# Attention values and softmax sums taken with the exponentials as the stationary operand

### What is the reference?

```python
x = L0_attn_x                                   # (2, 8192, 1024) float32
# attention on the layer-normed x: 16 heads of 64, keys = queries = values
xh = _layernorm(x).reshape(B, T, 16, 64)
x_centered = xh - jnp.mean(xh, axis=1, keepdims=True)
corr = jnp.einsum('bthd,bThd->bhtT', x_centered, x_centered)
corr = jax.nn.softmax(corr, axis=-1)
x = x + jnp.einsum('bhtT,bThd->bthd', corr, xh).reshape(B, T, D)
# feed-forward 1024 -> 4096 -> 1024, operands rounded to small float formats (q)
h = relu(q(einsum('bsd,hd->bsh', q(z, 4, 3), q(w1, 4, 3)) + q(b1, 4, 3), 5, 10))   # z = _layernorm(x)
y = q(einsum('bsh,dh->bsd', q(h, 4, 3), q(w2, 4, 3)) + q(b2, 4, 3), 5, 10)
x = x + where(keep, y / 0.8, 0)                 # keep: a fixed random mask
```

### Which lines change?

- `values` swaps the operands. The exponentials of 128 keys x 128 queries are stationary, and 65 columns move: the 64 value columns of a head and a column of ones. Four blocks of 128 queries and two heads make 8 matmuls a tile, into `nv[0]` and `nv[1]` (one PSUM bank for each head, queries on partitions). The column of ones gives the denominators, so `sm` and its matmuls are gone. In `vall`, in the buffers `vb` and in memory a tile of values has 130 columns instead of 128, with ones between the tiles (`VC`, `VT`).
- A pair's end: DVE inverts 4 columns and multiplies 4 x 64 for each head (`evacuate`) into the float32 tile `att`. PE transposes its four blocks in phase 2 (`att_transposes`) into an `aux` bank, and DVE adds the input from there in phase 3 (`residual`). `total`, `invert` and `normalise` are gone.
- The `aux` banks are no longer taken in turn. `aux_plan` walks the order and gives every user (unit, layer norm sums, pair's end) the bank that was free first; each waits for the user before it on that bank.
- The order of PE in a phase: scores, transposes, one feed-forward matmul, the values of one tile, scores, the values of the other tile, the rest of the feed-forward matmuls. In phase 1 both tiles of values come after the second scores.
- At the end of the last pair the float32 sums stand ahead of the rest of the late unit's matmuls.

The core of the diff:

```diff
@@ tensor_program @@
-        for kt in (2 * i, 2 * i + 1):
-            e = t["e"][(n * NKT + kt) % NE]
-            for c in range(0, 128, 32):
-                h = c // 64
-                te.matmul(t["nd"][c:c + 32, :], vb[:, kt * 128 + c:kt * 128 + c + 32],
-                          e[:, h * SW:(h + 1) * SW], start=(kt == 0), stop=(kt == NKT - 1),
-                          tile_position=(0, c))
...
+        for kt in [2 * i + w for w in which]:
             e = t["e"][(n * NKT + kt) % NE]
             for h in range(2):
+                if kt == 0 and n:
+                    te.wait_ge(S["ev_nv"], 2 * (n - 1) + h + 1)
+                for q in range(4):
+                    ins = te.matmul(t["nv"][h][:, q, :], e[:, h * SW + q * 128:h * SW + (q + 1) * 128],
+                                    vb[:, 1 + kt * VC + h * HD:1 + kt * VC + (h + 1) * HD],
+                                    start=(kt == 0 and q == 0), stop=(kt == NKT - 1 and q == 3))
...
+    def att_transposes(n):
+        te.wait_ge(S["ev_nv"], 2 * (n + 1))
...
+            aux_free(BEFORE["att", n])
+        if n:
+            te.wait_ge(S["resid"], n)
+        for q in range(4):
+            ins = te.transpose(att_bank(t, n)[:, q * 128:(q + 1) * 128], t["att"][:, q * 128:(q + 1) * 128],
+                               t["identf"])
+        ins.then_inc(S["attT"], 1)
...
+            if n and i == ATT_PH:
+                att_transposes(n - 1)
...
+            for fs, u, k in work[:1]:
+                ffn(fs, u, k)
+            if i > 1:
+                values(n, i - 1, (0,))
...
             scores(n, 2 * i + 1)
-            if i:
-                values(n, i - 1)
+            if i > 1:
+                values(n, i - 1, (1,))
+            elif i == 1:
+                values(n, 0)
...
+            for fs, u, k in work[1:]:
+                ffn(fs, u, k)
@@ vector_program @@
-        v.tensor_copy(t["num"], t["nd"]).then_inc(S["ev_nd"], 1)
-        v.tensor_copy(t["den"], t["sm"]).then_inc(S["ev_sm"], 1)
...
+        for h in range(2):
+            done(own(v.reciprocal(t["rd"][:, h * 4:(h + 1) * 4], t["nv"][h][:, :, h * 64])))
+            v.tensor_tensor(t["att"].rearrange("p (q c) -> p q c", q=4, c=128)[:, :, h * 64:(h + 1) * 64],
+                            t["nv"][h][:, :, 1 - h:HD - h],
+                            t["rd"][:, h * 4:(h + 1) * 4].unsqueeze(2).to_broadcast([128, 4, 64]), ALU.mult
+                            ).then_inc(S["ev_nv"], 1)
+    def residual(n):
...
+        v.wait_ge(S["attT"], n + 1)
         v.wait_ge(S[f"l_xo{n % 2}"], 16 * (n // 2 + 1))
+        v.tensor_tensor(r, att_bank(t, n), t["xo"][n % 2], ALU.add).then_inc(S["resid"], 1)
```

More of the change, by code:

```diff
@@ L103, with aux_plan, take @@
 AUX = aux_order()
+def aux_plan():
+    banks, prev = {}, {}
+    last = [("key",), ("att", NP - 2)]
+    ended = [0, 1]
+    clock = 2
+    def take(x, busy):
+        nonlocal clock
+        b = min((ended[b], b) for b in range(2) if b not in busy)[1]
+        banks[x], prev[x] = b, last[b]
+        last[b] = x
+        clock += 1
+        ended[b] = clock
+    running = set()
+    for n in range(NP, NPAIR):
+        for i in range(NPH):
+            if i == ATT_PH:
+                take(("att", n - 1), running)
+            if n % NP == 0 and i == 8:
+                take(("sum", n // NP - 1, 0), running)
+                take(("sum", n // NP - 1, 1), running | {banks["sum", n // NP - 1, 0]})
+            for fs, u, k in FFN_AT[n * NPH + i]:
+                if (fs, u) not in AUX:
+                    continue
+                if k == 0:
+                    take((fs, u), running)
+                    running = {banks[fs, u]}
+                if k == last_k(u):
+                    clock += 1
+                    ended[banks[fs, u]] = clock
+                    running = set()
+    take(("sum", NS - 1, 0), running)
+    take(("sum", NS - 1, 1), {banks["sum", NS - 1, 0]})
+    for u in range(NU):
+        take((NS - 1, u), set())
+    return banks, prev
+BANK, BEFORE = aux_plan()
 def units_ending(g):
@@ L270, in gpsimd_program @@
         g.wait_ge(S["norm_a"], 2 * (gr + 1))
-        g.dma_start(out=t["Vd"][7][:, gr * SW:(gr + 1) * SW], in_=t["vres"][7][:, gr * SW:(gr + 1) * SW]
-                    ).then_inc(S["s_v7"], 16)
+        part = slice(gr * 4 * VC + 2 if gr else 0, (gr + 1) * 4 * VC + 2)
+        g.dma_start(out=t["Vd"][7][:, part], in_=t["vres"][7][:, part]).then_inc(S["s_v7"], 16)
     def attention_end(n):
@@ L473, in output @@
         late = fs == NS - 2 and u >= NU2 - LATE
-        bank = t["late"][u % 2] if late else t["aux"][AUX[fs, NU1 + u] % 2]
+        bank = t["late"][u % 2] if late else t["aux"][BANK[fs, NU1 + u]]
         n = fs * NU2 + u
@@ L495, in output @@
         v.tensor_tensor(t["yo"][n % 2], z, r, ALU.add).then_inc(S["yout"], 1)
-    END = [(3, 3, 3, 3) if n < NP else (1, 1, 1, 1) if n % NP == 0 else (2, 3, 4, 5) for n in range(NPAIR)]
     for s in range(NS):
@@ L512, in vector_program @@
                     evacuate(n - 1)
-                if n and i == END[n][0]:
-                    total(n - 1)
-                for h in range(2):
-                    if n and i == END[n][1 + h]:
-                        invert(h)
-                if n and i == END[n][3]:
-                    normalise(n - 1)
+                if n and i == ATT_PH + 1:
+                    residual(n - 1)
                 if n < 7 and i % 4 == 0 and i:
@@ L773, in ffn @@
+        aux_free(BEFORE["sum", s, 1])
+        te.matmul(t["aux"][BANK["sum", s, 1]], t["onesf"], t["accq"], start=True, stop=True
+                  ).then_inc(S["lnsum"], 1)
     def ffn(fs, u, k):
@@ L923, in build_program @@
         with contextlib.ExitStack() as own:
-            vall = sb("vall", [128, NP * T], BF16, own)
-            t["vres"] = [vall[:, p * T:(p + 1) * T] for p in range(NP)]
-            t["vkt"] = vall.rearrange("p (g t c) -> p g t c", g=NP, t=NKT, c=128)
+            vall = sb("vall", [128, NP * VT], BF16, own)
+            t["vres"] = [vall[:, p * VT:(p + 1) * VT] for p in range(NP)]
+            pairs = vall.rearrange("p (g x) -> p g x", g=NP, x=VT)
+            tiles = pairs[:, :, 2:VT].rearrange("p g (t c) -> p g t c", t=NKT, c=VC)
+            t["vkt"] = tiles[:, :, :, 0:128]
+            t["vone"] = tiles[:, :, :, 128:VC]
+            t["vone0"] = pairs[:, :, 0:2]
         with contextlib.ExitStack() as own:
-            sb("held", [128, 7 * T], BF16, own)
+            sb("held", [128, 7 * VT], BF16, own)
             t["wl"] = two("wl", [128, 1024], F32, stack=own)
-        t["vb"] = two("vb", [128, T], BF16)
+        t["vb"] = two("vb", [128, VT], BF16)
         t["resid"].append(sb("resid1", [128, NP * SW], F32))
@@ L946, in build_program @@
         t["late"] = [t["sc"][0][:, 0:SW], t["sc"][1][:, 0:SW]]
-        t["nd"] = ps("nd", [128, SW], F32)
-        t["sm"] = ps("sm", [128, SW], F32)
+        t["nv"] = [ps(f"nv{h}", [128, SW], F32)[:, 0:4 * HD].rearrange("p (q c) -> p q c", q=4, c=HD)
+                   for h in range(2)]
         with contextlib.ExitStack() as own:
```

145 lines of the change are left out of this document (76 added, 69 removed).

### What did one profiled run look like?

One profiled execution on the slowest core, in us unless ns is written; L12 is line 12 of the kernel. 1 busy time (PEld: TensorE's weight loads), 2 busy tenths in 40 slices (PEclk: granted clock), 3 DMA queues, 4 the chain that ended last, 5 costly groups with the idle time before them and its releaser, 6 DMA issues.

```text
span 2308.4 us, 54506 instructions; the slowest of 8 cores (2295.6 to 2308.4 us)
## 1 busy us (share of the span) xinstructions
PE 2080.4 (90%) x19476; PEld 634.7 (27%) x19476; DVE 1404.0 (61%) x1854; ACT 2093.2 (91%) x2253; POOL 223.7 (10%) x255
## 2 busy tenths in 40 slices
PE   1278998998789999999999999999999999999776
PEld 1222332322222222222222222222222222223223
DVE  6767888888676676332586665233776664233882
ACT  3489999999999999999999999999999999997651
POOL 3411111111100000000000000000000000000000
PEclk9999999999999999999999999999999999999888
DMA  8957566656532233333433232333343332311243
GB/s 281 321 170 209 177 187 178 184 176 186 191 122 92 98 111 102 118 113 126 142 123 95 98 111 88 103 118 129 113 136 110 111 111 88 124 56 65 96 132 114
DMA packets 62131, 311.86 MB, mean 135 GB/s; under 512 B 8112, under 2 KB 12208, under 8 KB 47536
## 3 DMA queue, kind: packets, MB, share of 16 engines
q1 hardware_dynamic: 53424, 281.10, 38.4%
q0 software_dynamic: 8448, 27.27, 3.0%
HBM read 249.61 MB, written 58.72 MB: 134 GB/s over the span
## 4 chain that ended last, share of the span: by engine, by line
PE 44%; ACT 35%; issue 8%; DVE 6%; DMA 4%; ACTq 1%; DVEq 0%; SPq 0%; POOL 0%; POOLq 0%
ACT e L645 34%; PE aux L797 14%; PE sc L716 14%; PE nd L750 12%; PE sm L759 5%; DMA xb<-x_tok 2%; DVE st L349 2%; ACTq L644 1%; DVE tz L545 1%; DMA wl<-w_piece 1%; ACT vall L625 1%; DMA w1t<-w1q 0%; DMA b2q<-b2f 0%; DMA w2t<-w2q 0%; DVE den L406 0%
## 5 line engine op out<-in xcount | busy, mean ns | idle before, releaser
L645 ACT ACTIVATE e<-sc 128x1024 bf16<-128x1024 f32 x2048 | 1962.2, 1022 | 26.6 <-PE sc L716 13.2
L716 PE MATMUL sc<-kb 64*128 64x512 bf16 x4096 | 801.0, 386 | 67.6 <-ACT e L645 51.8
L750 PE MATMUL nd<-e,vb 128*32 128x512 bf16 x6400 | 492.5, 384 | 1.0 <-ACT e L645 1.0
L716 PEld LDWEIGHTS sc<-kb 64*128 64x128 bf16 x4096 | 205.9, 92 | 859.3 <-issue 859.0
L759 PE MATMUL sm<-e,ones 128*32 128x512 bf16 x4096 | 400.1, 380 | 0.0
L797 PE MATMUL aux<-xq,w1t 128*128 128x512 bf16 x1024 | 292.5, 386 | 18.6 <-DVE xq L546 13.1
L797 PE MATMUL aux<-hq,w2t 128*128 128x512 bf16 x960 | 271.6, 386 | 13.1 <-DMA w2t<-w2q 10.8
L480 DVE TENSOR_SCALAR ta<-aux,b2q 128x512 f32<-128x512 f32 x22 | 16.5, 749 | 260.7 <-PE aux L797 260.3
L387 DVE COPY num<-nd 128x512 f32<-128x512 f32 x31 | 21.4, 691 | 214.4 <-PE sm L759 214.4
L461 DVE TENSOR_SCALAR ta<-aux,b1q 128x512 f32<-128x512 f32 x96 | 71.2, 742 | 127.6 <-PE aux L797 124.1
L750 PEld LDWEIGHTS nd<-e,vb 128*32 128x32 bf16 x6400 | 97.0, 94 | 182.4 <-issue 182.4
(11 more groups left out here) (99 smaller groups left out, 1411.7 us busy)
## 6 DMA issues: line engine op xcount, KB each, us to landing
vb<-Vd SPq DMA_DIRECT2D x25, 2048.0 KB, 10.9
kb<-Kd SPq DMA_DIRECT2D x24, 2048.0 KB, 10.0
xb<-x_tok SPq DMA_DIRECT2D x16, 2048.0 KB, 11.5
wl<-w_piece SPq DMA_DIRECT2D x64, 512.0 KB, 4.2
w1t<-w1q SPq DMA_DIRECT2D x128, 256.0 KB, 3.2
w2t<-w2q SPq DMA_DIRECT2D x32, 1024.0 KB, 6.0
Kd<-kb SPq DMA_DIRECT2D x8, 2048.0 KB, 9.1
Vd<-vall SPq DMA_DIRECT2D x7, 2048.0 KB, 16.8
```

The lines of the kernel that those rows point to most:

```text
L645: a.activation(t["e"][k % NE], t["sc"][k % 2], AF.Exp, bias=t["shift"], scale=1.0).then_inc(S["exp"], 1)
L716: ins = te.matmul(t["sc"][k % 2][:, h * SW:(h + 1) * SW], kb[rows, kt * 128:(kt + 1) * 128], kb[rows, s * SW:(s + 1) * SW], start=True, st ...
L750: te.matmul(t["nd"][c:c + 32, :], vb[:, kt * 128 + c:kt * 128 + c + 32], e[:, h * SW:(h + 1) * SW], start=(kt == 0), stop=(kt == NKT - 1), ...
```

### How fast was the old version?

| | us |
|---|---|
| median of 3 runs (2312.49 to 2552.81) | 2313.41 |
| span of the profiled execution, slowest core | 2308.4 |
| PE busy | 2080.4 (90%) |
| ACT busy | 2093.2 (91%) |
| DVE busy | 1404.0 (61%) |
| POOL busy | 223.7 (10%) |
| exponentials (2048) | 1962.2 |
| scores matmuls (4096) | 801.0 |
| value matmuls (6400 and 1792) | 492.5 and 139.2 |
| denominator matmuls (4096) | 400.1 |
| feed-forward matmuls (1024, 960, 64) | 292.5, 271.6, 14.1 |

### What was expected?

PE was taken to pace feed-forward stretches, with ACT's exponentials as the floor. Terms -76 + 21 + 10 + 2 + 0.5 - 3 = -45.5 us, from 2308.4 plus 5.0, gave 2268 us, 2.0% faster; range 2248 to 2330.

### What happened to the run time?

Faster: a run takes 2.2% less time than it did.

The changed kernel took 2261.64 us (median of 4 runs, 2258.93 to 2263.22) beside 2312.95 for the kernel before, timed with it on one chip: a ratio of 0.978 with a 95% interval of 0.9765 to 0.9794, 2.2% faster. The prediction was 2268, 2.0% faster.

A forecast was written before the change was run, and what follows sets the result against it.

The forecast's parts named there:

- What bounds it: Stretches with feed-forward work: PE sets the pace at 0.97 us a tile, above ACT's floor of 0.92 us.
- p = 30 ns: New value matmuls: time from one weight load and 65-column matmul to the next, with the load hidden behind streaming.
- rival A: New value matmuls: load and streaming add up to 59 ns, 1.11 us a tile, about 2530 us; chance 0.08.
- B: New value matmuls: p between, 40 ns, 0.96 us a tile, -18 instead of -76, 2326 us; chance 0.14.
- PE's tile, 0.88 us: Steady tile on PE: scores 0.32, one feed-forward matmul 0.22, eight value matmuls at 0.030, 0.10 back to scores.
- 0.10 at changes to and from scores: PE's cycle of a phase: 0.10 us lost at each change of matmul kind to and from scores.
- -76 us for 1464 tiles: Tiles with feed-forward work: each falls from 0.972 to 0.92 us, -76 us in all.
- Pair ends, 1.0 us each, +21: 21 pair ends full of feed-forward work: waiting for DVE and float32 transposes cost 1.0 us each, +21 us.
- Banks, +10: Auxiliary banks at pair ends: PE waits for DVE's residual, 4 and 5 us in the last slice, three at 0.3; +10 us.
- The end, -3: After the last pair: PE's sums follow about 3 us earlier than in the kernel before, -3 us.
- Rival C: Phases without feed-forward work: PE's clock falls, 1.06 us a tile instead of 0.92, 2350 us; chance 0.04.
- D: Pair ends twice as dear, from two-instruction transposes with bare loads or later DVE: +25, 2293 us; chance 0.12.

The follow-up runs named there:

- the order alone: The kernel before with its own operands, numerators of one tile and one feed-forward matmul dealt to each gap: 1.0631 of the kernel before, 2454 us.
- the split transposes: Changed kernel with residual ahead of phase 3's units, phase 1's feed-forward matmuls in its first gap, transposes two and two over phase 2's gaps: 0.9702, 2244.5 us.

### Why the prediction came near, and which steps missed

- **What bounds it**: PE set the pace in the stretches with feed-forward work, and with PE's tile under ACT's, ACT does (108 to 109 exponentials in 100 us; four matmuls fewer shorten no tile).
- **p = 30 ns** held: 0.031 in the steady timeline, and three more matmuls a tile fit 0.030. Load and streaming do not add up, so rival A is out, and so is B. Three more matmuls a tile add the 0.09 us that p = 41 ns would, and with them the kernel took 2366 us, 40 more than B's 2326 at 40 ns: B was priced too low. The Trainium skill, page "TensorE: Matmul & The Clock Gate", section "Weight-path perf modes — Fast Weight Load (FWL) and DoubleRow", has fast loads at about twice the plain speed as measured; an estimate from that and from the 107 ns that its section "LDWEIGHTS (loading the stationary operand)" gives for 128 columns is 53 ns. The runs disagree: load and matmul together take 30 to 31 ns.
- **PE's tile, 0.88 us**, is 0.89 by the kernel with three more: the fixed part is 0.65, not 0.64, and the margin under ACT 0.03, not 0.04.
- **0.10 at changes to and from scores** was read rightly but was half the rule: the order alone shows the same price between column groups and the full array. The sum didn't need it, since the new values use the full array as the feed-forward matmuls do; that the missing half did no harm is luck. My expectation for the order alone did need it, and missed by some 140 us.
- **-76 us for 1464 tiles**: the pitch fell as forecast, but to ACT's 0.916 us and not to the rounded 0.92 of the sum. 1464 x (0.972 - 0.916) is 82 us, so this term was some 6 us too small.
- **Pair ends, 1.0 us each, +21**: the median end costs ACT 0.78 us, at tiles 4 and 5 as the prediction had it, and the 21 ordinary ones cost 18 us together. Two parts of the term were wrong, and in opposite senses. PE's extra was put at 1.2 us: a wait of 0.3 for DVE and 0.9 for the transposes. At most ends (pair 9, for one) the scores come 1.24 and 1.37 us after the ones before, where ACT needs 0.92. So they are 0.32 late behind the gap of phase 1, which holds the values of two tiles, and 0.45 behind the transposes. Those take 0.49 us (864.13 to 864.62): they are one instruction each, the lowest of the three values that the prediction named. A wait of 0.3 us or more for DVE's evacuation shows at pairs 17, 25 and 27 only. The other part is the lead of 0.36 us, under which a late score tile was to cost nothing. It isn't there. An exponential starts 0.55 us after its scores in steady running, and no shorter distance occurs in the whole stretch, so the scores have no lead to lose and all of the 0.77 us is lost.
- **Banks, +10**: the two stops are there, at the pairs and behind the operations that were named, but their removal is worth 14 us of the stretch, against the 9 booked for them. The wait of 5.45 us at the second was close to the 5 forecast; the clock at half behind each stop was not in the sum. The three small waits, booked at 0.3 us each, cost 0.9 at pairs 12, 20 and 28, and pairs 11 and 19 have one of 0.3. So this term was 7 us too small: some 17 instead of 10.
- **The end, -3**: from ACT's last exponential to the end it was 2308.4 - 2121.98 = 186.4 us, and is 2259.9 - 2076.48 = 183.4:

```profile
2080.20 0.60 PE L819 MATMUL sc<-rest,att 128*128 128x128 f32 x4
...
2080.98 0.69 DVE L466 TENSOR_TENSOR resid<-sc,xo 128x512 f32<-128x512 f32 x1 [2.20 <-PE sc L819]
...
2082.80 1.02 PE L904 MATMUL aux<-resid,onesf 128*128 128x512 f32 x2
```

  The residual's addition starts 4.5 us after ACT's end, and 9.2 in the kernel before.
- **Rival C**, the clock, did not come about with eight matmuls, and with four fewer it did, in the stretch without feed-forward work that C names. **D** did not come.

The sum of the parts came to -45.5, the span fell by 48.5. In the stretch with feed-forward work -43 was forecast (-76 + 21 + 10 + 2) and -46 came: the steady tiles gave 6 us more than booked and the pair ends took 3 less, the banks took 7 more. These misses nearly cancel, so the total is better than its terms, and that is luck.

### What carries over to other kernels?

Count not only PE's matmuls but its changes between row groups, column groups and the full array; a form that fits the neighbours can be mixed with them for nothing, and one that doesn't should stay in one block. With 128x128 bf16 weights, a load and 65 moving columns took 0.030 us here, where the columns alone would need 0.028 by the 0.22 us of 512, so the large operand can be the stationary one. When a PSUM bank is shared with a slow engine's queue, ask what stands ahead in that queue of the operation that frees it: one reordered line was worth 14 us here. Look also at the form of what you move: work taken from one gap of a paced engine to the next one was only moved, not saved, when neither had reserve (the split transposes). And where totals differ by less than their spread, compare the stretch that the edit touches.

### What did the runs show of the hardware beyond expectation?

- A change between four 32-column groups and the full array costs 0.10 us in both directions (0.32 us instead of 0.22), as does one between 64-row scores and either. Two more changes in each of 732 phases made the kernel 145 us longer than the one before.
- A float32 transpose of 128 x 128 takes 0.11 us of PE and one instruction (eight in a record of 1.09 us), where a float32 matmul with 512 moving columns is two instructions of 0.43 us.
- After PE had stood for 5.5 us, its matmuls ran at half clock for nearly 5 us. The clock also stood at half (0.50 from 560 to 620 us) in a stretch in which PE did score matmuls and four value matmuls for each tile, and at full (1.00) with eight. Less work on PE was no gain there: those 60 us held 62 exponentials instead of 66.
